# Layer one of a graph network: 21 counted and 11 gathered tiles a step, own base columns, three pairs of count banks

### What does this kernel compute?

```python
h = jnp.maximum(_layernorm(x, axis=-1), 0.0)
msgs = h[src]
summed = jax.ops.segment_sum(msgs, dst, num_segments=n)
cnt = jax.ops.segment_sum(jnp.ones_like(dst), dst, num_segments=n)
x = x + relu(concat([h, summed / maximum(cnt, 1)]) @ W + b)      # layer one
h = jnp.maximum(_layernorm(x, axis=-1), 0.0)
x = x + layer_two(h, edge_index, edge_attr_4, edge_attr_8)       # layer two
```

### What does the change do?

A step counts 21 tiles in place of 20, so the chunks of gathered rows begin later in the edges, at 99 x 21 tiles. A gathered chunk of layer one has 11 tiles in place of 12; the number of such chunks, 104, stays. Since they no longer coincide with the chunks of layer two, they get destinations of their own to find the base column of each, in an additional load and two reductions at the start. The counting uses three pairs of PSUM banks in place of two, and three one-hot buffers in place of four. There are now 2079 counted tiles, in 17 blocks of 128 in place of 16, in the decoding and the transposes before the steps.

```diff
-T = 20
+T = 21
 ND = 99
-FIRST0 = ND * T // C
-I0 = S - FIRST0
+C0 = 11
+CHUNK0 = P * C0
+E0 = ND * T * P
+I0 = -(-(E - E0) // CHUNK0)
+MASKED0 = (E0 + I0 * CHUNK0 - E) // C0
+RING = 3
...
-        hot_key = shared[:, 0:2 * KEYS].bitcast(bf16).rearrange("p (b e) -> p b e", b=4)
-        hot_lo = act2[:, 0, 0:2 * P].bitcast(bf16).rearrange("p (b e) -> p b e", b=4)
+        hot_key = shared[:, 0:RING * KEYS // 2].bitcast(bf16).rearrange("p (b e) -> p b e", b=RING)
+        hot_lo = act2[:, 0, 0:RING * P // 2].bitcast(bf16).rearrange("p (b e) -> p b e", b=RING)
...
-        PS_COUNT, PS_DENSE, PS_ROWS, PS_MLP = 0, 4, 5, 4
+        PS_COUNT, PS_DENSE, PS_ROWS, PS_MLP = (0, 2, 6), 4, 5, 4
...
+            sp.dma_start(dst_own[0:I0 - 1], dst[E0:E0 + (I0 - 1) * CHUNK0].rearrange("(p e) -> p e", e=CHUNK0)).then_inc(dst_in, 16)
+            sp.dma_start(dst_own[I0 - 1:I0], dst[E - CHUNK0:E].rearrange("(p e) -> p e", e=CHUNK0)).then_inc(dst_in, 16)
...
-                sp.dma_start(src_sb[:, slot], edges_of(s + FIRST0, src)).then_inc(L0.src_in[slot], 16)
-                sp.dma_start(dst_sb[:, slot], edges_of(s + FIRST0, dst)).then_inc(L0.dst_in[slot], 16)
+                sp.dma_start(src_sb[:, slot, 0:C0], gathered_edges(s, src)).then_inc(L0.src_in[slot], 16)
+                sp.dma_start(dst_sb[:, slot, 0:C0], gathered_edges(s, dst)).then_inc(L0.dst_in[slot], 16)
...
-                    for c in range(C):
+                    for c in range((C0, C)[k]):
                         pool.indirect_dma_start(
...
-                act.wait_ge(counted, m * T + k + 5)
+                act.wait_ge(counted, m * T + k + 1 + RING)
...
             reach(slice(0, P), slice(0, 2), dst_two)
             reach(slice(0, S - full), slice(2, 3), dst_rest[0:S - full].unsqueeze(1))
+            reach(slice(0, I0), slice(3, 4), dst_own.unsqueeze(1))
...
             def hot_of(m, slot, k):
                 dve.wait_ge(counted, m * T + k + 1)
-                nc.vector.tensor_scalar(hot_lo[:, k % 4], iota16[:, 0:P], lo_now[:, slot, k:k + 1], None, ALU.is_equal)
-                nc.vector.tensor_scalar(hot_key[:, k % 4], iota16, code_now[:, slot, k:k + 1], None, ALU.is_equal).then_inc(hot, 1)
+                nc.vector.tensor_scalar(hot_lo[:, k % RING], iota16[:, 0:P], lo_now[:, slot, k:k + 1], None, ALU.is_equal)
+                nc.vector.tensor_scalar(hot_key[:, k % RING], iota16, code_now[:, slot, k:k + 1], None, ALU.is_equal).then_inc(hot, 1)
...
-            pe.sem_inc(counted, 4)
+            pe.sem_inc(counted, RING)
...
                 for b in range(2):
-                    ins = nc.tensor.matmul(ps[:, PS_COUNT + 2 * (k % 2) + b, 0:KEYS // 2], hot_lo[:, k % 4],
-                                           hot_key[:, k % 4, b * (KEYS // 2):(b + 1) * (KEYS // 2)], start=True, stop=True)
+                    ins = nc.tensor.matmul(ps[:, PS_COUNT[k % RING] + b, 0:KEYS // 2], hot_lo[:, k % RING],
+                                           hot_key[:, k % RING, b * (KEYS // 2):(b + 1) * (KEYS // 2)], start=True, stop=True)
                 ins.then_inc(counted, 1)
...
-                for c in range(g * GRP, g * GRP + GRP):
+                tiles = range(g * GRP, min(C0, g * GRP + GRP))
...
+                for c in tiles:
                     ins = nc.tensor.matmul(ps[64:97, PS_ROWS, 0:W], rows[:, slot, c], onehot0[:, c],
```

More of the change, by code:

```diff
@@ L26 @@
 W0 = 96
-T = 20
+T = 21
 ND = 99
-FIRST0 = ND * T // C
-assert FIRST0 * C == ND * T
-I0 = S - FIRST0
+C0 = 11
[3 more added lines that the diff above has]
+MASKED0 = (E0 + I0 * CHUNK0 - E) // C0
+assert E0 + I0 * CHUNK0 - E == MASKED0 * C0 and I0 >= ND + 2 and I0 <= P
+RING = 3
+assert T % RING == 0
 D = 6
@@ L38 @@
 TREST = TILES - (TB - 1) * P
+TURNS = -(-TB // 4)
 NPASS0 = (N // D + 1) * (N // W0 + 2)
@@ L158, in is_first, with gathered_edges @@
     return isinstance(s, int) and s == 0
+def gathered_edges(s, a):
+    first = min(E0 + s * CHUNK0, E - CHUNK0) if isinstance(s, int) else None
+    rows = a[first:first + CHUNK0] if isinstance(s, int) else a[bass.ds(s * CHUNK0 + E0, CHUNK0)]
+    return rows.rearrange("(p c) -> p c", c=C0)
 def edges_of(s, a):
@@ L203, in gnn @@
         agg1 = agg[0:F]
-        low = sb("low", [P, 3])
-        span = sb("span", [P, 4])
+        low = sb("low", [P, 4])
+        span = sb("span", [P, 5])
         base0 = sb("base0", [P, S])
@@ L209, in gnn @@
         base_at = sb("base_at", [1, S], i32)
+        own_base = base[:, 0:I0]
         span_row = sb("span_row", [P, P + ND])
@@ L217, in gnn @@
         code_tab = h_flat[:, 0:TILES]
-        lo_tab = h_flat[:, TILES:TILES + TILES // 2].bitcast(f16)
+        lo_tab = h_flat[:, TILES:TILES + (TILES + 1) // 2].bitcast(f16)
         dense_sb = sb("dense_sb", [P, NH3])
@@ L222, in gnn @@
         lo_now = sb("lo_now", [P, 2, T])
-        chunk_span = sb("chunk_span", [P, 3 * P])
+        chunk_span = sb("chunk_span", [P, 4 * P])
         widest = sb("widest", [P, 8])
@@ L234, in gnn @@
         rows = sb("rows", [P, 2, C, F + 1])
-        onehot0 = onehot[:].rearrange("p a c w -> p (a c w)")[:, 0:C * W].rearrange("p (c w) -> p c w", w=W)
+        onehot0 = onehot[:].rearrange("p a c w -> p (a c w)")[:, 0:C0 * W].rearrange("p (c w) -> p c w", w=W)
         shared = sb("shared", [P, 2 * C * 2 * 3 * MUL + C * 3 * MUL])
@@ L255, in gnn @@
         counts = pool_flat[:, 0:M_SLOT].bitcast(bf16).rearrange("p (a e) -> p a e", a=2)
-        hot_key = shared[:, 0:2 * KEYS].bitcast(bf16).rearrange("p (b e) -> p b e", b=4)
-        hot_lo = act2[:, 0, 0:2 * P].bitcast(bf16).rearrange("p (b e) -> p b e", b=4)
+        hot_key = shared[:, 0:RING * KEYS // 2].bitcast(bf16).rearrange("p (b e) -> p b e", b=RING)
+        hot_lo = act2[:, 0, 0:RING * P // 2].bitcast(bf16).rearrange("p (b e) -> p b e", b=RING)
         iota16 = pool_flat[:, M_ALL:M_ALL + KEYS // 2].bitcast(f16)
-        assert 5 * TB * P <= M_ALL and TILES % 2 == 0 and T % 4 == 0
+        assert 5 * TB * P <= M_ALL and TB == 17
         def stage(k):
@@ L265, in gnn @@
         lows = stage(1)[:, 0:TILES]
+        dst_own = pool_flat[0:I0, 3 * TB * P + 2 * CHUNK:3 * TB * P + 2 * CHUNK + CHUNK0].bitcast(i32)
         dst_two = pool_flat[:, 3 * TB * P:3 * TB * P + 2 * CHUNK].bitcast(i32).rearrange("p (q e) -> p q e", q=2)
@@ L293, in gnn @@
         ps = ctx.enter_context(nc.psum_tensor("ps", [P, 8, 512], f32))
-        PS_COUNT, PS_DENSE, PS_ROWS, PS_MLP = 0, 4, 5, 4
+        PS_COUNT, PS_DENSE, PS_ROWS, PS_MLP = (0, 2, 6), 4, 5, 4
+        assert len(PS_COUNT) == RING
         PS_SUM, PS_TURN, COMB = 6, 7, 2 * P
         h_dram = [nc.dram_tensor(f"h{k}_dram", [N, F], f32, kind="Internal").ap() for k in range(2)]
-        low_dram = nc.dram_tensor("low_dram", [3 * P], f32, kind="Internal").ap()
-        span_dram = nc.dram_tensor("span_dram", [4 * P], f32, kind="Internal").ap()
+        low_dram = nc.dram_tensor("low_dram", [4 * P], f32, kind="Internal").ap()
+        span_dram = nc.dram_tensor("span_dram", [5 * P], f32, kind="Internal").ap()
         tile_dram = nc.dram_tensor("tile_dram", [TB * P], f32, kind="Internal").ap()
@@ L395, in write_h @@
                     sp.dma_start(by_node(h_dram[k])[:, q], by_quarters(h_sb[0:NP])[:, q]).then_inc(h_out, 16)
-            sp.wait_ge(spans, 10)
-            sp.dma_start(low_dram.rearrange("(q p) -> p q", q=3), low[:]).then_inc(spans_out, 16)
-            sp.dma_start(span_dram.rearrange("(q p) -> p q", q=4), span[:]).then_inc(spans_out, 16)
+            sp.wait_ge(spans, 12)
+            sp.dma_start(low_dram.rearrange("(q p) -> p q", q=4), low[:]).then_inc(spans_out, 16)
+            sp.dma_start(span_dram.rearrange("(q p) -> p q", q=5), span[:]).then_inc(spans_out, 16)
             sp.dma_start(tile_dram.rearrange("(b p) -> p b", p=P), tile_low[:]).then_inc(spans_out, 16)
@@ L403, in _ @@
             sp.dma_start(base0[:], low_dram[0:S].unsqueeze(0).broadcast_to([P, S])).then_inc(spans_in, 16)
-            sp.dma_start(chunk_span[:], span_dram[0:3 * P].unsqueeze(0).broadcast_to([P, 3 * P])).then_inc(spans_in, 16)
-            sp.dma_start(span_row[:, 0:P], span_dram[3 * P:4 * P].unsqueeze(0).broadcast_to([P, P])).then_inc(spans_in, 16)
+            sp.dma_start(own_base, low_dram[3 * P:3 * P + I0].unsqueeze(0).broadcast_to([P, I0])).then_inc(spans_in, 16)
+            sp.dma_start(chunk_span[:], span_dram[0:4 * P].unsqueeze(0).broadcast_to([P, 4 * P])).then_inc(spans_in, 16)
+            sp.dma_start(span_row[:, 0:P], span_dram[4 * P:5 * P].unsqueeze(0).broadcast_to([P, P])).then_inc(spans_in, 16)
             by_chunk = tile_dram[0:TILES].rearrange("(s t) -> t s", t=T)
@@ L541, in _ @@
             nc.scalar.activation(h3[0:NP, :, F:2 * F], h_sb[0:NP], ACT.Copy).then_inc(split, 1)
-            act.sem_inc(evacuated, 2)
+            act.sem_inc(evacuated, RING)
             act.sem_inc(act2_done, 1)
@@ L549, in _ @@
             passes0 = act.value_load(npass0[0:1, 0:1], min_val=1, max_val=NPASS0)
-            act.wait_ge(h3_ready, 4)
```

(97 more changed lines are left out.)

### What does the profiler show before the change?

How to read it: one execution, slowest core, us unless ns; L and a number is a source line. 1 busy time by engine, 2 the same in 40 slices (tenths; PEclk the granted TensorE clock), 3 DMA queues, 4 the chain that set the end, 5 groups by cost and what they waited for, 6 DMA issues and landing times.

```text
span 6001.1 us, 134767 instructions
## 1 busy us (share of the span) xinstructions
PE 4898.9 (82%) x38750; PEld 3085.6 (51%) x38750; DVE 4237.1 (71%) x10657; ACT 3438.6 (57%) x10669; POOL 4432.3 (74%) x4507
## 2 busy tenths in 40 slices
PE   1988888888858888888888888888888888888887
PEld 1666666666645444444444444444444444444444
DVE  5777777777736776777777777777777777777676
ACT  1878877787824555555555555555555555555554
POOL 3777777777766777777777777777777777777775
PEclk9999999999967999999999888888999999999998
DMA  3000000000001111111111111111111111111111
GB/s 64 13 13 13 13 13 13 13 13 13 13 12 25 18 18 19 19 19 18 18 19 19 19 18 18 19 19 19 18 19 19 19 19 19 19 18 19 19 19 23
DMA packets 530308, 110.92 MB, mean 18 GB/s; under 512 B 451026, under 2 KB 527621, under 8 KB 530274
## 3 DMA queue, kind: packets, MB, share of 16 engines
q0 software_dynamic: 143616, 73.65, 8.3%
q1 hardware_dynamic: 386016, 36.70, 5.1%
q10 hardware_dynamic: 642, 0.17, 0.0%
HBM read 105.30 MB, written 4.81 MB: 18 GB/s over the span
## 4 chain that ended last, share of the span: by engine, by line
POOL 55%; issue 23%; PE 9%; DMA 5%; ACT 2%; DVE 2%; POOLq 1%; SPq 0%; DVEq 0%; ACTq 0%
POOL rows L495 55%; PE ps L1233 4%; DMA rows<-h_dram,src_sb 3%; PE ps L1219 1%; DMA src_sb<-in_src 1%; ACT shared L611 1%; PE ps L1194 1%; DVE both L1012 1%; PE ps L1174 1%; ACT shared L609 1%; PE ps L1202 1%; PE ps L1242 0%; PE ps L1214 0%; POOLq L135 0%; PE ps L1249 0%
## 5 line engine op out<-in xcount | busy, mean ns | idle before, releaser
L495 POOL DMA_INDIRECT rows<-h_dram,src_sb x4476 | 4402.2, 984 | 1470.9 <-issue 1449.9
L1233 PE MATMUL ps<-both,onehot 128*56 128x256 f32 x6456 | 1746.8, 419 | 0.0
L561 ACT ACTIVATE both<-ps 125x600 bf16<-125x600 f32 x1980 | 1262.9, 680 | 303.1 <-PE ps L1124 284.4
L1005 DVE TENSOR_TENSOR both<-ps,shared 128x768 f32<-128x768 f32 x807 | 771.7, 956 | 841.6 <-PE ps L1219 745.1
L1233 PEld LDWEIGHTS ps<-both,onehot 128*56 128x56 f32 x6456 | 837.9, 140 | 730.2 <-issue 288.3
L607 ACT ACTIVATE shared<-rows 128x32 f32<-128x32 f32 x807 | 187.2, 232 | 1715.0 <-DMA rows<-h_dram,src_sb 1715.0
L611 ACT ACTIVATE shared<-rows,sh_sb 128x24 f32<-128x24 f32 x3228 | 1006.0, 312 | 0.0
L609 ACT ACTIVATE shared<-rows,sh_sb 128x8 f32<-128x8 f32 x3228 | 921.1, 285 | 0.0
L1124 PE MATMUL ps<-shared,act 128*128 128x300 bf16 x3960 | 845.3, 299 | 86.9 <-DVE shared L885 25.7
L1219 PE MATMUL ps<-w_sb,act 64*128 64x256 f32 x6456 | 832.0, 377 | 0.0
L1021 DVE TENSOR_REDUCE both<-both 128x96 f32<-128x768 f32 x807 | 763.5, 946 | 27.7
(11 more groups left out here) (158 smaller groups left out, 3689.6 us busy)
## 6 DMA issues: line engine op xcount, KB each, us to landing
rows<-h_dram,src_sb POOLq DMA_INDIRECT x4476, 2.4
rad_sb<-in_edge_attr SPq DMA_DIRECT2D x538, 24.0 KB
sh_sb<-in_edge_attr SPq DMA_DIRECT2D x269, 24.0 KB
src_sb<-in_src SPq DMA_DIRECT2D x373, 6.0 KB
dst_sb<-in_dst SPq DMA_DIRECT2D x373, 6.0 KB
h_dram<-h_sb SPq DMA_DIRECT2D x8, 390.6 KB
x_sb<-in_x SPq DMA_DIRECT2D x1, 1562.5 KB
both<-in_dst SPq DMA_DIRECT2D x1, 1536.0 KB
```

The lines of the kernel that those rows point to most:

```text
L495: pool.indirect_dma_start(out=rows[:, slot, c, 0:F], out_offset=None, in_=h_dram[k], in_offset=bass.IndirectOffsetOnAxis(ap=src_sb[:, slot ...
L561: nc.scalar.activation(counts[0:LO, slot, 0:HI * TD].rearrange("p (b h e) -> p b h e", b=2, e=TD)[:, :, :, k * D:k * D + D], ps[0:LO, PS_C ...
L1005: nc.vector.tensor_tensor(prod[slot][:, ts, 4 * B:7 * B].rearrange("p t (g w u) -> p t g w u", g=3, w=MUL), weights_of(slot, g)[:, :, 0:3 ...
L1233: ins = nc.tensor.matmul(ps[0:W, PS_SUM, 0:4 * B], onehot[:, slot, c], features, start=(c == 0), stop=(c == C - 1))
```

### What were the times without the change?

| | before |
|---|---|
| median of the runs | 5996.22 us |
| the profiled execution, its time | 6002.9 us |
| the profiled execution, its span | 6001.1 us |
| TensorE busy | 4898.9 us, 82% |
| VectorE busy | 4237.1 us, 71% |
| ScalarE busy | 3438.6 us, 57% |
| GpSimd busy | 4432.3 us, 74% |
| chain that ended last | GpSimd 55%, issue 23%, TensorE 9%, DMA 5% |
| mean granted clock of TensorE | 0.929 |

### What was expected?

GpSimd's back-to-back gathers were taken to pace layer one's steps, with the other engines deciding how much of the saving arrives. The sum was 5996 - 104 - 7 + 6 = 5891 us, range 5862 to 5935.

### Faster or slower?

Change in run time: -1.7%.

| | before | after |
|---|---|---|
| median of the runs | 5996.22 us | 5894.17 us (5892.97 to 5905.9, 3 runs) |
| the profiled execution: time, span | 6002.9, 6001.1 us | 5905.9, 5904.1 us |
| GpSimd busy | 4432.3 us | 4337.9 us |
| VectorE busy | 4237.1 us | 4287.2 us |
| ScalarE busy | 3438.6 us | 3407.0 us |

The changed kernel takes 0.9832 of the time before (95% interval 0.981 to 0.9854), 102 us less. The first view is the windows of the kernel after, 600 to 1000 us, which answers to the earlier trace rows.

The account below looks back on a forecast made before the run.

Parts of the forecast that it names:

- The main cause: Layer one's 104 steps: GpSimd's gathers set the pace; one fewer per step saves at most 104 x 1.32 = 137 us.
- The floor of the gathers: Layer one: GpSimd's floor falls from 15.85 to 14.5 us a step; step put at 14.8, between floor and 15.3.
- layer one in all: Layer one: 99 steps save 1.05 us each, 104 us, and the five that only gather save 6.6 us.
- The twenty-first tile and the third pair of banks: Layer one's counting: tile adds 0.67 us on VectorE, 0.64 on ScalarE; third pair recovers part of ScalarE's 2.9 us waiting.
- The start: Start-up: two reductions of 1408 columns, 3.5 us, plus a seventeenth block in decoding and transposes; 6 us taken in all.
- Layer two: Layer two: same gathers and sums, so no change.
- The way to the other side: Layer one: with three one-hot buffers the ring's turn paces steps at 16.1 us, kernel near 6020 us; slower given 0.04.

### Why was the prediction right?

The prediction was 5891 us, faster; 5894 was measured. The main cause is the one it named; that the sum came within 3 us is in part luck. GpSimd gathers back to back all through layer one, so a step lasts as long as its gathers, and the change takes one of twelve away. Shown by itself: the kernel before with one gather a step left out, and nothing else changed, took 5886.8 us, 112 less than the 5999.2 beside it; the changed kernel with a twelfth gather put back took 6041.4 us in its one run, 147 more than the 5894.2 without it, and 121 of these lie in layer one.

- **The floor of the gathers.** It was put at 14.5 us a step, with eleven gathers at the old 1.32 us, and the step at 14.8, since the counting was to hold it above that floor. The gathers paced the steps after the change too, at 14.77 us, since each took 1.038 us in place of 1.016. Here the argument was off: the distance to 14.5 was laid to the counting, but it came from the gathers themselves. With ten gathers the changed kernel's step went to 14.23 us, which is the counting's own pace. The number of 14.8 us was right for a partly wrong reason. For layer one in all the forecast was 111 us less, and 102.5 were measured.
- **The twenty-first tile and the third pair of banks.** The forecast had the tile add about 0.65 us to a counting chain of 14.6 us a step, and the third pair of PSUM banks recover part of it. Both were right: with eleven gathers, 20 tiles and two pairs the step was 14.72 us, with 21 tiles and two pairs 15.33, and the kernel took 5965.6 us. With three pairs and 21 tiles the counting alone turns in 14.23 us, so the pair recovers more than the tile adds.
- **The start.** Its growth was sized at 6 us and measured at 25.3. This is the term of the sum that was furthest off. The reductions were right (3.2 us against 3.5). Missed was that the new load of 103 partitions runs on one DMA engine: VectorE waited 21.0 us for it, and over the last 12 of them the DMA share was 0.06 to 0.08. With that load cut into 96 and 7 partitions the first gather started 17.6 us sooner, 7.7 us later than before the change, near the 6 of the forecast, and the kernel took 5879.7 us.
- **Layer two.** No change was forecast; between the two profiled executions it is 18.0 us shorter, which hid the error at the start; this is the luck in the sum. Its code is the same. In the four profiled variants of the changed kernel the same stretch took 4095.9 to 4112.3 us, and in the two profiles of the kernel before and its variant 4115.6 and 4114.6, so most of the 18 us lies within what the stretch varies by. What moves it was not tried. It also means that the kernel times of two variants can differ by some 15 us that are not of layer one.
- **The way to the other side.** The forecast named as the way to a slower kernel that three one-hot buffers in place of four would pace the step at 16.1 us. They did not. TensorE's waits for VectorE's tables rose from 4.8 to 41.5 us in 800, but stayed hidden behind the gathers. What four buffers would give beside three pairs of banks was not run.

The 102.5 us of layer one can be split so: less the 63 us between the last gather of layer one and layer two, the stretch has 1248 gathers of 1.332 us before and 1144 of 1.364 us after. The 104 fewer are 138 us, and the 0.032 us that the others take longer give 37 back. This only divides the measured total; it is no check of it.

### What carries over to other kernels?

When one engine issues its work back to back with no wait, count what it does in a step: moving one item to engines with slack gains close to that item's time (here 1.07 us a step of the gather's 1.32), until the next chain is level. Ask what keeps that chain level; here it was a third pair of banks, without which the changed kernel was 71 us slower. With 20 counted tiles two pairs kept up with the gathers, so a third should have been worth nothing there; that was argued and not run. And look at the partition count of every new load: two DMAs that use many engines can be much quicker than one that uses a single engine.

### What did the runs show of the hardware?

**A gather is longer beside the counting.** In the last steps of layer one nothing is counted; there the windows of the kernel before show 48 gathers in 45.27 us, 0.943 each:

```profile
1717.00:1777.00 60.00, 12.06 (x98) 9.35 (x98) 5.29 (x14) 0.00 (x0) 45.27 (x48) 0.50 0.10 14
```

Above that, a step's gathers took 12 x 0.073 = 0.88 us beside 20 counted tiles before, and 11 x 0.095 = 1.05 us beside 21 after. Over the five kernels before, after, and with ten, eleven and twelve gathers, the excess is 43 to 51 ns a counted tile. With two pairs of banks and 21 tiles, where the counting set the pace, it was only 26 ns (284.86 / 287 = 0.993 us a gather), so the toll also depends on how the two engines' work falls together. The trace shows this inside a step: the gathers are of two kinds. In the kernel after, five of them from 800.63 to 806.56 us took 4.71 us, 0.94 each, while VectorE, which stood waiting for TensorE in between, wrote 7 high-part tables (L907); the next six, from 806.86 to 815.07 us, took 6.68 us, 1.11 each, while VectorE wrote 15. One gather of each kind, and VectorE's wait:

```profile
802.21 0.26 DVE L920 COPY dense_sb<-ps 126x97 f32<-126x97 f32 x1 [1.20 <-PE ps L1162]
803.12 0.94 POOL L514 DMA_INDIRECT rows<-h_dram,src_sb  x1 [0.30 <-issue]
808.26 1.14 POOL L514 DMA_INDIRECT rows<-h_dram,src_sb  x1 [0.30 <-issue]
```

The other engines too are busier where VectorE is, so this goes with VectorE's work without proving it the cause. The Trainium skill, "SBUF — State Buffer", section "Who interferes with whom", says that some VectorE operations, `tensor_scalar` among them, can enter modes in which they take the port pair shared with GpSimd and block it. The excess agrees with that, but no run here took the operation away or showed its mode, so the mechanism is not shown.

**TensorE's granted clock rose when its waits shrank.** Between 600 and 1000 us it was 0.97 before, where TensorE waited 60.6 us in 800 for gathered rows, 0.94 with twelve gathers and 21 tiles, where it waited 90.4, 0.99 after, where it waited 54.8, and 1.00 in the three variants whose traces show no such wait (ten gathers; two pairs of banks; the kernel before with eleven). 1.00 is the level of 2.4 GHz, the others are means that hold some time at 1.2. Where the gathers set the pace, the step did not follow the clock.
